# Row scores as products of all 128 rows, and the first tile's last steps ahead of the second's

## The edit

The row-score step takes its two products over all 128 rows, where it took one over rows 0 to 63 and one over rows 64 to 127; the results are the same, since the added rows of `kdiag` are zero. In the tail four lists change: VectorE takes the first tile's `peak` right after its `xn3`, ahead of `p1_t:1`; GpSimd takes the first tile's row scale (`xq`) ahead of `norm3:1` and the first tile's bias addition (`yb`) ahead of the second's row scale (`xq:1`); TensorE takes the first tile's last product (`y1`) ahead of the second tile's transposes (`xq:1`); ScalarE takes the first tile's scaling (`ys`) ahead of the second tile's copy (`xq:1`). All other steps keep their order.

```diff
--- before.py
+++ after.py
@@ -289,26 +289,26 @@
                 warm:7:9 kx xn0_t vx xn0_t:1 q q:0:1 q:1 row kc row:0:1 z cen max row:0:2 row:0:3 sc sc:0:1 row:1
                 av max:0:1 row:1:1 row:1:2 sc:0:2 av:0:1 row:1:3 max:1 sc:0:3 sc:0:4 av:0:2 av:0:3 av:0:4 sc:1
                 sc:1:1 max:1:1 proj av:1 sc:1:2 sc:1:3 av:1:1 sc:1:4 xn1_t av:1:2 av:1:3 av:1:4 up up:0:1 wqk
-                proj:1 gate v1 up:0:2 down up:0:3 xn1_t:1 down:0:1 gate:1 up:1 down:0:2 down:0:3 up:1:1 up:1:2
-                x2_t down:1 s1 up:1:3 down:1:1 down:1:2 down:1:3 p1_t x2_t:1 o1 s1:1 warm:7:4 p1_t:1 warm:7:1
-                o1:1 xq warm:7:6 xq:1 y1 warm:7:4 y1:1
+                proj:1 gate v1 up:0:2 down up:0:3 xn1_t:1 down:0:1 gate:1 up:1 down:0:2 down:0:3 up:1:1 up:1:2 x2_t
+                down:1 s1 up:1:3 down:1:1 down:1:2 down:1:3 p1_t x2_t:1 o1 s1:1 warm:7:4 p1_t:1 warm:7:1 o1:1 xq
+                warm:7:6 y1 xq:1 warm:7:4 y1:1
                 """),
             "vector": listed("""
                 norm0 mask rq xn0 xn0:1 k_rows k_dve k_dve:0:1 q k_dve:0:2 vr q:0:1 row row:0:1 q:1 max row:0:2
-                scales row:0:3 row:1 max:0:1 row:1:1 max:1 row:1:2 row:1:3 attn max:1:1 proj norm1 xn1 xn1_t
-                w_fp8 attn:1 proj:1 norm1:1 gate xn1:1 pick xn1_t:1 down down:0:1 down:0:2 gate:1 down:0:3 pick:1
-                norm2 down:1 s1 down:1:1 down:1:2 down:1:3 norm2:1 p1_t o1 s1:1 norm3 p1_r:1 xn3 p1_t:1 o1:1
-                norm3:1 peak xq xn3:1 peak:1 xq:1 x4 ys:1 yb:1 x4:1
+                scales row:0:3 row:1 max:0:1 row:1:1 max:1 row:1:2 row:1:3 attn max:1:1 proj norm1 xn1 xn1_t w_fp8
+                attn:1 proj:1 norm1:1 gate xn1:1 pick xn1_t:1 down down:0:1 down:0:2 gate:1 down:0:3 pick:1 norm2
+                down:1 s1 down:1:1 down:1:2 down:1:3 norm2:1 p1_t o1 s1:1 norm3 p1_r:1 xn3 peak p1_t:1 o1:1 norm3:1
+                xq xn3:1 peak:1 xq:1 x4 ys:1 yb:1 x4:1
                 """),
             "scalar": listed("""
                 wk wq idents kx xn0_t xn0_t:1 vhi q k_act:0:3 q:0:1 q:1 kc gates z cen sc sc:0:1 w_up w_up:0:1
                 sc:0:2 sc:0:3 sc:0:4 w_up:0:2 sc:1 sc:1:1 sc:1:2 sc:1:3 xn1_t sc:1:4 khat w_up:0:3 up up:0:1 wqk
-                gate v1 up:0:2 xn1_t:1 up:0:3 up:1 gate:1 up:1:1 x2_t up:1:2 up:1:3 s1 p1_t x2_t:1 s1:1 p1_t:1
-                xu xq xq:1 ys
+                gate v1 up:0:2 xn1_t:1 up:0:3 up:1 gate:1 up:1:1 x2_t up:1:2 up:1:3 s1 p1_t x2_t:1 s1:1 p1_t:1 xu
+                xq ys xq:1
                 """),
             "gpsimd": listed("""
                 ident norm0 centre bias x_bu sums bias:1 bias_r zred w_lo w_lo:0:1 w_lo:0:2 norm1 w_gate w_fp8
-                w_lo:0:3 norm1:1 norm2 v1 norm2:1 norm3 norm3:1 xq xq:1 yb
+                w_lo:0:3 norm1:1 norm2 v1 norm2:1 norm3 xq norm3:1 yb xq:1
                 """),
         }
 
@@ -953,11 +953,9 @@
                     pe.wait_ge(max_done[s], g - 1)
                 elif s >= 1:
                     pe.wait_ge(max_done[s - 1], g + 3)
-                half = P // 2
                 o = quarters(ROWB + 2 * (g % 2))
                 for i in range(2):
-                    r = slice(half * i, half * i + half)
-                    nc.tensor.matmul(o[:, 2 * i:2 * i + 2, :], qst[r, s, g, :], kdiag[r, g, 2 * i:2 * i + 2, :],
+                    nc.tensor.matmul(o[:, 2 * i:2 * i + 2, :], qst[:, s, g, :], kdiag[:, g, 2 * i:2 * i + 2, :],
                                      start=True, stop=False)
                 for i in range(2):
                     last = nc.tensor.matmul(o[:, 2 * i:2 * i + 2, :], identb[:, :],
```

## What the kernel has to compute

```python
x = x + tanh(g_xattn[0]) * attention_16_heads(layernorm(x), ctx, mask)      # softmax over 154 keys
x = x + tanh(g_ffn[0])   * top2_of_8_experts(layernorm(x))                   # silu(x W1) W2
x = x + tanh(g_xattn[1]) * attention_cos_features(layernorm(x), ctx)         # one head, 154 keys
x = x + tanh(g_ffn[1])   * fp8_gemm(layernorm(x).astype(bf16))               # below

def fp8_gemm(x):
    x_q = (x / s_in).astype(float8_e4m3fn)
    k_q = (kernel / s_k).astype(float8_e4m3fn)
    return (x_q @ k_q * (s_in * s_k)).astype(bf16) + bias
```

## Baseline

| | |
|---|---|
| time, median of 3 runs | 58.32 us (58.22 to 58.34) |
| profiled execution: its own time / span of its slowest core | 58.3 us / 56.5 us |
| spans of the eight cores | 55.3 to 56.5 us |
| busy share: TensorE, VectorE, ScalarE, GpSimd | 85%, 69%, 52%, 44% |
| share of the chain that ended last: TensorE, VectorE, DMA, ScalarE | 63%, 17%, 9%, 2% |

### One profiled run, no edit

How to read it: one execution, slowest core, us unless ns; L and a number is a source line. 1 busy time by engine, 2 the same in 40 slices (tenths; PEclk the granted TensorE clock), 3 DMA queues, 4 the chain that set the end, 5 groups by cost and what they waited for, 6 DMA issues and landing times.

```text
span 56.5 us, 1466 instructions; the slowest of 8 cores (55.3 to 56.5 us)
## 1 busy us (share of the span) xinstructions
PE 47.9 (85%) x543; PEld 34.3 (61%) x543; DVE 39.0 (69%) x125; ACT 29.5 (52%) x69; POOL 25.0 (44%) x55
## 2 busy tenths in 40 slices
PE   4999679897999999799999999999999794956300
PEld 2338559553644677465889999999998541603000
DVE  2823579898997095762495877589977966699850
ACT  0841568863299469706799775407297405304000
POOL 5955560039988895808152820000390033047400
PEclk9999999999999999999999999999999999999965
DMA  0494899998000000000000000000000000000011
GB/s 0 126 277 77 218 265 302 342 325 309 28 12 0 0 0 0 0 0 12 0 12 0 6 6 0 0 12 0 0 6 0 0 0 0 0 0 0 0 46 46
DMA packets 1591, 3.42 MB, mean 61 GB/s; under 512 B 176, under 2 KB 1200, under 8 KB 1328
## 3 DMA queue, kind: packets, MB, share of 16 engines
q1 hardware_dynamic: 1296, 3.05, 18.7%
q10 hardware_dynamic: 288, 0.28, 1.5%
HBM read 3.20 MB, written 0.13 MB: 59 GB/s over the span
## 4 chain that ended last, share of the span: by engine, by line
PE 63%; DVE 17%; DMA 9%; issue 4%; ACT 2%; SPq 1%; DVEq 0%
PE ps L1093 11%; PE ps L1029 9%; DMA mask_sb<-mask 9%; PE ps L963 5%; PE ps L960 3%; PE ps L1075 3%; PE ps L997 3%; PE ps L1077 3%; PE ps L920 3%; PE ps L1076 3%; DVE acc L784 3%; PE ps L1002 2%; PE ps L1130 2%; DVE inv_sum L734 2%; DVE xq_t L847 2%
## 5 line engine op out<-in xcount | busy, mean ns | idle before, releaser
L364 POOL TENSOR_TENSOR rstd<-var_e,half_neg 128x1 f32<-128x1 f32 (+1 forms) x7 | 4.1, 582 | 17.3 <-DVE var_e L647 17.3
L1152 PE MATMUL ps<-const-float32-0.0 128*128 128x512 bf16 x24 | 7.9, 473 | 0.8 <-PEq L1227 0.8
L1093 PE MATMUL ps<-w_sb,h_sb 128*128 128x128 f32 x64 | 8.4, 279 | 0.0
L551 ACT ACTIVATE probs<-ps 128x512 f32<-128x512 f32 x10 | 5.6, 596 | 5.1 <-PE ps L1002 5.1
L1093 PEld LDWEIGHTS ps<-w_sb,h_sb 128*128 128x128 f32 x64 | 7.6, 192 | 0.2 <-issue 0.2
L712 DVE TENSOR_REDUCE neg_max<-ps 128x4 f16<-128x616 f32 x8 | 6.3, 803 | 1.0 <-PE ps L963 0.8
L784 DVE SCALAR_TENSOR_TENSOR acc<-ps,wx,acc 128x128 f32<-128x128 f32 x14 | 4.9, 351 | 1.4 <-PE ps L1093 0.9
L576 ACT ACTIVATE h_sb<-ps 128x512 f32<-128x512 f32 x8 | 4.6, 589 | 2.2 <-PE ps L1077 2.1
L1075 PE MATMUL ps<-xn_hi,w_hi 128*128 128x128 f16 x32 | 5.7, 219 | 0.0
L1077 PE MATMUL ps<-xn_hi,w_lo 128*128 128x128 f16 x32 | 5.7, 219 | 0.0
L1076 PE MATMUL ps<-xn_lo,w_hi 128*128 128x128 f16 x32 | 5.7, 219 | 0.0
(11 more groups left out here) (193 smaller groups left out, 110.8 us busy)
## 6 DMA issues: line engine op xcount, KB each, us to landing
w_sb<-w SPq DMA_DIRECT2D x2, 1024.0 KB, 10.6
rest_sb<-w_rest SPq DMA_DIRECT2D x1, 263.5 KB, 6.1
ctxw_sb<-w_ctx SPq DMA_DIRECT2D x1, 193.0 KB, 5.5
mask_sb<-mask SPq DMA_DIRECT2D x1, 154.0 KB, 4.9
ctx_wk_sb<-ctx_wk ACTq DMA_DIRECT2D x1, 148.5 KB, 3.2
x_sb<-x SPq DMA_DIRECT2D x1, 128.0 KB, 3.0
first_sb<-w_first ACTq DMA_DIRECT2D x1, 128.0 KB, 5.1
out<-x SPq DMA_DIRECT2D x2, 64.0 KB, 1.6
```

The source lines that it names most:

```text
L551: nc.scalar.activation(probs[:, s, u, :], bank(SCB + n % 2), ACT.Exp).then_inc(probs_ready, 1)
L1093: last = nc.tensor.matmul(down_place(s, e), h_sb[:, s, 2 * e + c, :], w2_sb[:, 2 * e + c, :], start=(c == 0), stop=(c == 1))
L1152: nc.tensor.matmul(bank(idle), zero.broadcast_to([P, P]), zero.broadcast_to([P, 4 * P]), start=True, stop=True)
```

## Timing with the edit

Run time went down by 1.1%.

The kernel takes 57.62 us (median, 57.15 to 58.05) after 58.3 us: ratio 0.989 with a 95% interval of 0.986 to 0.992, which is 0.6 us faster (0.45 to 0.8 us). The ratio is taken over fast runs alone, so it differs a little from the 0.68 us between the two medians, which hold the slower runs too. The forecast was 57.5 us.

A forecast was written before the change was run, and what follows sets the result against it. The prediction took TensorE's matmuls (about 13 to 22 us) and VectorE's second-tile work in the tail to set the end. Row scores 0.5 us plus tail 0.35 us gave 0.85 us, so 57.5 us, range 57.1 to 58.0 us.

The forecast's parts named there:

- the 0.08 us itself: Row scores on TensorE: a step's 0.61 us becomes 0.53 us, the difference read as cost of going between 64-row and 128-row products.
- Eight steps, six counted: Row scores on TensorE: six of eight steps each lose 0.08 us, 0.5 us in all.
- the first two steps: Row scores: the first two of eight steps come ahead of a wait for other engines, so they are not counted.
- The rival, slower at 59.0 us: Row scores: 64-row pairs run side by side, eight steps grow 0.13 us each, tail returns 0.35; chance of slower 0.08.
- The gain is inherited: After the row scores: all later work inherits the 0.5 us, as TensorE has hardly a gap up to 42 us.
- The tail, 0.35 us forecast: VectorE's work on the second tile: earlier start about 0.2 us, shorter last quantizing step up to 0.27 us; 0.35 us counted.
- the first tile's peak: Tail on VectorE: with this moved into an earlier idle place, the second tile can start about 0.2 us earlier.
- The other term: Second tile's last quantizing step, 0.56 us beside GpSimd's bias addition: up to 0.27 us less, but another VectorE step may slow.

## Looking back

### Why the prediction was right, and where its terms were off

**The main cause.** TensorE works through the row scores without a gap, and each change between 64-row products and products of another shape holds it for 0.11 us. Before, a step that follows 128-row products changed shape twice, at its score pair and at its mask pair (0.24 and 0.37 us). Now the two score products take 0.26 us instead of running side by side in 0.13 us, but two changes, 0.21 us, are gone: 0.08 us for a step. The prediction read the 0.08 us itself as the cost of the changes. That reading was wrong, and the net came out right because it was taken as the measured 0.61 us less four 128-row products, which holds whatever the 0.61 us is made of. The stretch from the first transposes of row maxima to the first reciprocal fell from 9.11 to 8.73 us. With the 128-row products alone that stretch took 8.74 us and the kernel 57.77 us, ratio 0.992 (0.988 to 0.995). With the mask products over 64 rows as well (a kernel that leaves half of the mask out of the row maxima), a pair took 0.13 us beside its like and the extra 0.11 us stood only at the ends of a run of such pairs. The Trainium skill, TensorEngine Tiling (Array Packing), section Tiling Modes, says that changing the tiling mode drains the engine; the trace agrees in so far as each change costs TensorE time, 0.11 us here; the drain itself it does not show.

**Eight steps, six counted.** The prediction took 0.08 us from each of six steps, 0.5 us. The size of the net gain was right, the count was not: five steps gained, 0.38 us in the stretch. The sixth, the second tile's last, follows the weighted values, whose products write 32 output rows each. It has to pay for a change of shape at its start in either form, so it lost one change and gained one product: 0.61 us before, 0.63 us after (its score products took 0.37 us after, those of the other steps 0.26 to 0.27). The step that failed is the multiplication of one step's gain by the steps on the path, without a look at what stood ahead of each. That the first two steps would give nothing held: 2.58 us before, 2.59 us after, from the first row-score step to the first transposes of maxima. The reason given, a wait for other engines behind them, fits the second step: the product behind it waits for a step of ScalarE and starts 1.48 us behind the first step's start in both kernels. The first step itself took 0.52 us in both. It starts out of a wait of TensorE, so it probably lost one change only, like the last step.

**The rival, slower at 59.0 us.** It held that the 64-row products run side by side and that each step would only grow by one product. The first half is true: with the score and mask products all over 64 rows, pairs followed each other after 0.13 us. But the 0.61 us of a step held 0.21 us of shape changes, more than the 0.13 us of the extra product.

**The gain is inherited.** The prediction let all later work inherit what the row scores gave. From the first reciprocal to the second tile's third residual addition the two traces take the same 26.66 us, and nothing was given back.

**The tail, 0.35 us forecast, 0.29 us measured.** The prediction expected 0.2 us from the first tile's peak, moved into an idle place of VectorE. The second tile's normalisation did start 0.21 us earlier, counted from that tile's third residual addition. With only the peak and the row scale moved, the tail fell from 5.25 to 5.00 us, 0.25 us: 0.22 us of it by the earlier start of the normalisation. That is most of the whole tail's 0.29 us.

The other term, up to 0.27 us for taking GpSimd's bias addition away from the last quantizing step, was sized at 0.15 us once a collision elsewhere was allowed for, and gave less. The step did fall from 0.56 to 0.29 us. But the addition now stands beside the exponent step on VectorE, which rose from 0.23 to 0.38 us, and GpSimd's row scale for the second tile now waits behind the addition: it ends at 52.93 us, just before the last product at about 52.98 us. The scaling needs both, and which of the two held it stays open; it started 0.28 us behind the product's start, after 0.26. Between the second tile's normalisation and its scaling 2.61 us became 2.52, a gain of 0.09 us; against the kernel with only the peak and row scale moved, the tail gained 0.04 us. With the addition put on VectorE instead, the exponent step took 0.23 us, the last quantizing step 0.29 us, and the tail 4.80 us, 0.16 us shorter than in the changed kernel. That is what leaving the addition on GpSimd costs there.

**The sum.** The forecast gain was 0.85 us, the measured one 0.6 us (0.45 to 0.8), and the traces show 0.38 + 0.29 = 0.67 us. Of the difference to the traces, 0.12 us is one step too many in the row scores. The other 0.06 us is in the tail, where two errors partly cancelled: the peak and row scale gave 0.05 us more than was counted for the peak, and the collision that moved instead of going away took 0.11 us.

### What to carry to other kernels

Cutting products to the rows that they need pays where their neighbours have the same shape. Here a lone pair saved one product of 0.13 us and cost two changes of shape, 0.21 us; an estimate from these figures is that longer products, of 512 columns (0.22 us), would about break even, which no run tried. Before you multiply one step's gain by the number of steps, look at what stands ahead of and behind each of them. Before you move a GpSimd operation away from a VectorE step, look at which VectorE step it will stand beside next; a small addition may be better on VectorE, if that engine waits anyway.

### What the runs showed of the hardware

Two 64-row products on the two halves of the rows run side by side: 0.13 us for the pair at 308 columns, and 0.26 us for two 128-row ones, both at a granted clock of 1.00 (2.4 GHz). I had read the 0.24 us of such a pair as two products in a row.

What the 0.11 us of a change is made of, the runs do not separate. The trace of the kernel before shows that the loading of weights, about 0.10 us each, does not run ahead there: the mask pair's first load starts at 13.59 us and its product at 13.60 us, 0.01 us later. The 512-column product, which follows products of its own shape, has its load at 14.35 us and starts at 14.48 us, 0.13 us later. With the score and mask products all over 64 rows the same two figures return, 0.01 us at a change of shape and 0.13 us inside a run of pairs.

A GpSimd addition of 128x128 bf16, 0.42 to 0.43 us, lengthened the VectorE step beside it in all six kernels that leave it on GpSimd: xq_t, with two inputs in SBUF, 0.54 to 0.57 us instead of 0.29, and fh, with one input in SBUF and its output there, 0.38 instead of 0.23 us. The Trainium skill, SBUF — State Buffer, section Who interferes with whom, says that VectorE and GpSimd share a pair of ports, which a VectorE step with two SBUF inputs also needs, and that the later one waits until the other has finished. The trace agrees as far as it goes: xq_t started just after GpSimd's addition and ended 0.14 to 0.15 us behind its end, in the kernel before and in the one with only the peak and row scale moved. That is less than the 0.29 us that xq_t takes otherwise, so part of its time had passed by then.

GpSimd's steps were longer too: the first step of its row scale took 0.37 to 0.40 us beside a VectorE step with two inputs in SBUF, and 0.26 to 0.27 us elsewhere.
